# Sixteen of 238 edge groups gathered from x before the table exists, on one Trainium2 core

## The chip, the cores and the metric

The program runs on one core of a Trainium2 chip. The metric is device time in microseconds (us) of one execution. Engines are named as in the profile: PE (TensorE), ACT (ScalarE), DVE (VectorE), POOL (GpSimd), SP (SyncE, which here only issues DMAs); PEld is PE's weight load.

## The reference, cut to what matters

There are N = 12500 nodes with 256 features and 212500 edges sorted by destination (100000 drawn edges in both directions and one loop per node).

```python
def _L0_gnn_ref(x, edge_index, W_gcn, b_gcn, W_V):
    H = l2_normalize_rows(x)
    XW = H @ W_gcn
    deg = segment_sum(1, dst);  norm = rsqrt(deg)[src] * rsqrt(deg)[dst]
    z_local = segment_sum(XW[src] * norm[:, None], dst) + b_gcn
    z_global = beta / n * (H @ (H.T @ H) @ W_V)
    return l2_normalize_rows(relu(z_local + z_global))

xn = layernorm(x)
x = x + _L0_gnn_ref(xn, ...) + _L0_mix_ref(xn[None], ...)[0]   # mix: linear attention, 8 heads of 64
x = x + _L0_ffn_ref(layernorm(x)[None], ...)[0]                # shared MLP + top 2 of 4 experts
```

The sum over edges is linear, so the kernel sums scaled rows of x first and multiplies by W_gcn afterwards. A row's factor `c_` (one number per node) holds the layer norm's scale, the row's norm and the source degree.

## The kernel before, in words

**Opening.** SP loads all of x into SBUF in 14 pieces. DVE, PE and ACT count the degrees from the edge list, ACT and DVE take the statistics of x, and DVE works out the column of factors `c_`. Then ACT and DVE write a table: for each of 98 tiles of 128 nodes the scaled row, split into three bf16 parts (768 numbers, 1536 bytes a row). Two tiles are one step `u` of 49 (`t_scale`, `rest` L1462, `t_second`, `third` L1467); seven slots of SBUF hold steps, and SP writes each to DRAM (L957). POOL does nothing but its first memsets until all 49 writes are in (`table_written`).

**Gathers.** An edge group is 7 tiles of 128 edges. `pool_group` (L262) gathers the 7 x 128 source rows of a group from the table with 7 indirect DMAs into one of two slots of `G`. It waits until the group before last has been summed (`s_agg`). DVE builds a one-hot of the destinations (L268), PE sums the group with 42 bf16 matmuls (`pe_group`, L281) into bank 0 or 1, and DVE adds that to `zT` in SBUF (`dve_group_add`, L293). There are 237 such groups and a last short one, 1661 gathers in all.

**Key stage.** For each of the 98 tiles: ACT scales the rows of x, PE transposes them, PE makes keys and values (`pe_kv`, L346), ACT squares them (L354, L357), DVE reduces and normalises (`dve_kv`, L372 to L382), PE accumulates k^T v (`pe_dots`, L392) and the Gram matrix of x (`pe_hth`, L399, L401). PE's order in tile i is: transpose of i+1, keys and values of i, dots of i-1, Gram of i, edge group i. One group is summed per tile.

**Middle and pairs.** `pe_mid` folds the accumulated matrices (four more groups between its steps). Then 49 pairs of tiles take the output projections, norms, gates and experts, with two to four groups per pair placed by a written pattern (`PAT`, `END`). This part is not touched except that group numbers shift by 16.

Each engine works in order, and so does each DMA queue's issuer: an instruction of SP that waits holds all behind it.

## Time and profile before

| | us |
|---|---|
| median of 3 runs (lowest, highest) | 2395.38 (2393.96, 2400.26) |
| profiled execution, its own time | 2396.74 |
| its span | 2394.5 |
| PE busy, share | 1916.1, 80% |
| POOL busy, share | 1604.0, 67% |
| DVE busy, share | 1357.5, 57% |
| ACT busy, share | 981.2, 41% |
| DMA, mean | 169 GB/s |

Busy time counts instructions only; an engine's waits for a semaphore and the steps between instructions are not in it. POOL's gather instruction is the making of its descriptors, the bytes move later. Matmul ends are modelled. The granted clock of PE is given as a share of 2.4 GHz.

### The profile page before, as it was taken

What the parts mean: (1) busy time and instruction counts of PE and PEld (TensorE: products, weight loads), DVE (VectorE), ACT (ScalarE), POOL (GpSimd) and SP (SyncE); (2) the same over time, 40 slices, a digit from 0 to 9 for tenths busy, and PEclk for the clock granted to TensorE, in tenths of its full rate; (3) what the DMA queues carried; (4) which work ended last, traced back from release to release, by engine and by line L of the source; (5) the groups of instructions that cost most, each with busy time, mean ns of one, the idle gap of its engine ahead of it and who ended that gap; (6) DMA issues with size and microseconds to landing.
All of it is one profiled execution on the core that took longest, in us unless ns stands there. A gap on an engine that the chain in (4) does not pass through costs nothing.

```text
span 2394.5 us, 52121 instructions
## 1 busy us (share of the span) xinstructions
PE 1916.1 (80%) x16720; PEld 1371.4 (57%) x16720; DVE 1357.5 (57%) x4694; ACT 981.2 (41%) x2520; POOL 1604.0 (67%) x1669
## 2 busy tenths in 40 slices
PE   3107878888878887875898999999999999898877
PEld 3104555555555555554666666666766666666655
DVE  6895444444444444442566666666666666666544
ACT  8893333334333333331343343334434333343323
POOL 0007777777777777777777777777777777777770
PEclk9999999989998999987999999999999999999989
DMA  8186555565555655555566566666566665666650
GB/s 263 39 309 193 171 163 168 163 172 168 164 170 164 170 168 166 170 163 160 168 172 179 172 172 176 174 174 175 170 173 175 175 173 171 170 180 172 173 168 15
DMA packets 181081, 405.87 MB, mean 169 GB/s; under 512 B 34036, under 2 KB 100639, under 8 KB 180879
## 3 DMA queue, kind: packets, MB, share of 16 engines
q0 software_dynamic: 106304, 326.67, 48.6%
q1 hardware_dynamic: 74574, 76.76, 9.9%
q8 instruction: 95, 1.56, 0.3%
q14 instruction: 108, 0.88, 0.1%
HBM read 371.23 MB, written 32.07 MB: 168 GB/s over the span
## 4 chain that ended last, share of the span: by engine, by line
POOL 48%; issue 22%; PE 16%; DVE 6%; ACT 4%; DMA 4%; DVEq 0%; SPq 0%; POOLq 0%; ACTq 0%
POOL G L262 48%; PE bank L658 4%; DMA G<-table,sidx 3%; PE bank L281 3%; PE bank L526 2%; ACT arena L1131 2%; DVE arena L1462 1%; DVE G L1467 1%; PE bank L809 1%; PE bank L777 1%; PE bank L784 1%; PE bank L647 1%; PE bank L519 1%; ACT arena L1118 1%; PE bank L806 1%
## 5 line engine op out<-in xcount | busy, mean ns | idle before, releaser
L262 POOL DMA_INDIRECT G<-table,sidx x1661 | 1603.2, 965 | 727.9 <-issue 708.1
L281 PE MATMUL bank<-oh,G 128*128 128x64 bf16 x9966 | 377.0, 202 | 290.7 <-DMA G<-table,sidx 290.7
L281 PEld LDWEIGHTS bank<-oh,G 128*128 128x128 bf16 x9966 | 351.5, 104 | 345.3 <-DMA G<-table,sidx 273.2
L346 PE MATMUL bank<-wkv,arena 128*128 128x512 f32 x784 | 386.3, 639 | 0.0
L658 PE MATMUL bank<-arena,w 128*128 128x256 f32 x1176 | 288.8, 397 | 0.0
L372 DVE TENSOR_REDUCE arena<-arena 128x16 f32<-128x1024 f32 x98 | 119.6, 1220 | 262.8 <-ACT arena L357 262.8
L658 PEld LDWEIGHTS bank<-arena,w 128*128 128x128 f32 x1176 | 229.5, 199 | 57.7 <-issue 25.0
L346 PEld LDWEIGHTS bank<-wkv,arena 128*128 128x128 f32 x784 | 159.3, 215 | 160.1 <-issue 160.1
L667 ACT ACTIVATE arena<-bank,hb 128x256 f32<-128x256 f32 x294 | 123.0, 469 | 271.0 <-PE bank L658 270.8
L526 PE MATMUL bank<-mp,arena 128*128 128x512 f32 x392 | 186.3, 598 | 0.0
L293 DVE TENSOR_TENSOR zT<-zT,bank 128x128 f32 x238 | 68.4, 287 | 162.0 <-PE bank L281 112.6
L268 DVE TENSOR_TENSOR oh<-dloc,iota_w 128x448 bf16<-128x448 bf16 x238 | 147.7, 620 | 10.3 <-issue 10.3
L354 ACT ACTIVATE arena<-bank 128x512 f32<-128x512 f32 x98 | 58.5, 597 | 176.4 <-PE bank L346 176.4
L392 PEld LDWEIGHTS bank<-arena 128*128 128x128 f32 x784 | 102.9, 191 | 48.3 <-issue 46.4
L336 ACT ACTIVATE arena<-bank 128x256 f32<-128x256 f32 x98 | 37.5, 383 | 203.7 <-PE bank L329 203.7
L298 DVE SCALAR_TENSOR_TENSOR arena<-arena 128x8 f32<-128x8 f32 (+2 forms) x199 | 33.4, 168 | 153.1 <-ACT arena L604 78.9
L519 PE MATMUL bank<-wg,arena 128*128 128x256 f32 x392 | 111.2, 408 | 5.1 <-issue 5.1
L809 PE MATMUL bank<-w,arena 128*128 128x256 f32 x392 | 112.4, 410 | 0.0
L392 PE MATMUL bank<-arena 128*128 128x128 f32 x784 | 103.4, 275 | 1.7 <-DVE arena L382 1.7
L526 PEld LDWEIGHTS bank<-mp,arena 128*128 128x128 f32 x392 | 72.0, 194 | 50.9 <-issue 48.0
L357 ACT ACTIVATE arena<-bank 128x512 f32<-128x512 f32 x98 | 58.5, 597 | 102.1 <-PE bank L346 102.1
L617 ACT ACTIVATE arena<-arena 128x256 f32<-128x256 f32 x98 | 53.5, 593 | 109.3 <-DVE arena L597 109.3
(241 smaller groups left out, 2808.8 us busy)
## 6 DMA issues: line engine op xcount, KB each, us to landing
G<-table,sidx POOLq DMA_INDIRECT x1661
arena<-in_x SPq DMA_DIRECT2D x194, 128.0 KB, 3.4
table<-G SPq DMA_DIRECT2D x49, 384.0 KB, 2.5
out_rows<-arena SPq DMA_DIRECT2D x97, 128.0 KB
zT<-in_x SPq DMA_DIRECT2D x13, 896.0 KB, 11.3
wkv<-in_w_kvT SPq DMA_DIRECT2D x1, 1024.0 KB, 6.4
arena<-in_dst_t SPq DMA_DIRECT2D x1, 830.5 KB, 4.7
sidx<-in_src_t SPq DMA_DIRECT2D x1, 830.5 KB, 6.7
```

The costliest lines, as they stand in the source:

```text
L262: pool.indirect_dma_start(G[:, s * K + j, :], None, table, bass.IndirectOffsetOnAxis(ap=sidx[:, n:n + 1], axis=0)).then_inc(S[f"gat{s}"], 16)
L268: nc.vector.tensor_tensor(oh[:, s, 0:k, :], dloc[:, ds(g * K, k)].unsqueeze(2).to_broadcast([P, k, W]), iota_w[:, :].unsqueeze(1).to_broad ...
L281: last = nc.tensor.matmul(AGG[s][:, c, :], G[:, s * K + j, o_:o_ + P], oh[:, s, j, :], start=(j == 0 and part == 0 and c == 0), stop=(j == ...
L293: nc.vector.tensor_tensor(win, win, AGG[s], ALU.add).then_inc(S["acc"], 1)
L346: last = nc.tensor.matmul(pb[bank][:, :], ttk[:, s, c, :], wkv[:, c, half * INNER:(half + 1) * INNER], start=(c == 0), stop=(c == 1))
L372: nc.vector.tensor_reduce(msum, sq, AX, ALU.add).then_inc(ch, 1)
L392: last = nc.tensor.matmul(pb[4][:, h * P:h * P + P], vs[:, s, h * P:h * P + P], ks[:, s, h * P:h * P + P], start=False, stop=False, skip_g ...
L519: nc.tensor.matmul(pb[2][:, t * D:t * D + D], ag[:, t, c * P:c * P + P], wg[:, c, :], start=(c == 0), stop=(c == 1))
L526: last = nc.tensor.matmul(pb[3 + t][:, :], ttf[:, t, c * P:c * P + P], mp[:, c, :], start=(c == 0), stop=(c == 1))
L658: last = nc.tensor.matmul(H1PS[m], w1[:, c, m, :], uT[:, c, :], start=(c == 0), stop=(c == 1))
L667: nc.scalar.activation(h1[:, m, :], H1PS[m], ACT.Relu, bias=hb[:, m:m + 1]).then_inc(S["h1e"], 1)
L809: last = nc.tensor.matmul(OPS[t], h2[:, 1 + r, o_:o_ + P], w3[:, 1 + r, :], start=False, stop=(r == 1))
```

## The change

- **A new source for groups 0 to 15.** POOL gathers their 112 edge tiles (`NSE`) straight from x (fp32, 1 KB a row) before it turns to the table. They land three at a time (a chunk, 38 in all) in one of three slots of `land`, which shares its memory with the weights `w1` and `w3`; SP writes each chunk to `stash` in DRAM. POOL waits for a slot's write before it fills it again.
- **SP's order.** The first 24 chunks (`BEFORE`) are written ahead of the first table write; the other 14 come one after every third table write. The loads of `w1` and `w3` come after the last. A second small table, `srow`, gets the low 7 bits of the source numbers.
- **The factor by lookup.** In the key stage, for each stashed group, DVE compares the broadcast low bits with the partition number (a 128x896 one-hot, `dve_stash_who`), PE multiplies it with `c_` as three bf16 parts `c3` (21 matmuls of 98 columns, `pe_stash_look`), and DVE picks the column by the high bits and sums along it (7 instructions, `dve_stash_scale`). The factor goes into the destination one-hot, in fp32 (`dve_stash_onehot`), and PE sums the raw rows with 14 fp32 matmuls of 64 columns (`pe_stash_sum`).
- **Twelve tiles are one body.** In a body ten tiles sum a gathered group and two (the 6th and the 12th) a stashed one. Eight bodies and two more tiles make the 98, so the key stage takes 82 gathered groups instead of 98. The lookup's results lie in bank 0 (or 1), the same bank that the group of the body's 3rd (9th) tile sums into.
- **Clearing.** `zT` is cleared 16 tiles ahead, the first 16 tiles by one memset. The three matrices of the middle (`sp_mid`) are loaded after the key stage's x instead of ahead of it.

```diff
-NWEIGHTS = 18
+NWEIGHTS = 13
+NLATE = 5
+NS = 16
+NSE = NS * K
+BT = 12
+SCH = 3
+LANDS = 3
+BEFORE = 24
...
+        def pool_stash(pool, n):
+            t, k = SCHUNKS[n]
+            slot = n % LANDS
+            wait(pool, S[f"so{slot}"], n // LANDS * 16)
+            stand(pool)
+            for j in range(k):
+                pool.indirect_dma_start(land[:, slot, j, :], None, x,
+                                        bass.IndirectOffsetOnAxis(ap=sidx[:, t + j:t + j + 1], axis=0)
+                                        ).then_inc(S[f"sg{slot}"], 16)
+
+        def sp_stash(sp, n):
+            t, k = SCHUNKS[n]
+            slot = n % LANDS
+            sp.wait_ge(S[f"sg{slot}"], n // LANDS * (16 * SCH) + 16 * k)
+            stand(sp)
+            sp.dma_start(stash[:, t:t + k, :], land[:, slot, 0:k, :]).then_inc(S[f"so{slot}"], 16)
...
+        def dve_stash_who(dve, n):
+            dve.wait_ge(S["s_src"], n * 16 + 16)
+            wait(dve, S["s_oh"], 2 * n)
+            nc.vector.tensor_scalar(ohT, srcB.rearrange("p (n k) -> p k n", k=K), pcol, None,
+                                    ALU.is_equal).then_inc(S["s_ohT"], 1)
+
+        def pe_stash_look(pe, n, bank, ks, added):
+            pe.wait_ge(S["s_ohT"], n + 1)
+            if 0 in ks:
+                wait(pe, S["acc"], added)
+            else:
+                pe.wait_ge(S["s_c"], n * K + ks[0])
+            for at_, k in enumerate(ks):
+                for v in range(3):
+                    last = nc.tensor.matmul(pb[bank][:, at_ * NT:at_ * NT + NT], ohT[:, k, :], c3[:, v, :],
+                                            start=(v == 0), stop=(v == 2))
+            last.then_inc(S["s_lk"], 1)
+
+        def dve_stash_scale(dve, n, bank, ks):
+            dve.wait_ge(S["s_lk"], 2 * n + (1 if 0 in ks else 2))
+            for at_, k in enumerate(ks):
+                nc.vector.scalar_tensor_tensor(lkj[:, k, :], iota[:, 0:NT], shi[:, ds(n * K + k, 1)],
+                                               pb[bank][:, at_ * NT:at_ * NT + NT], ALU.is_equal, ALU.mult,
+                                               accum_out=csrc[:, k:k + 1]).then_inc(S["s_c"], 1)
...
+        def pe_stash_sum(pe, n, slot, added):
+            pe.wait_ge(S["s_raw"], n * 16 + 16)
+            pe.wait_ge(S["s_oh"], 2 * n + 2)
+            pe.wait_ge(S["acc"], added)
+            for k in range(K):
+                for c in range(2):
+                    last = nc.tensor.matmul(AGG[slot][:, c, :], raw[:, k, c * P:c * P + P], ohc[:, k, :], ...)
...
             for to, of in early:
                 sp.dma_start(to, of).then_inc(S["weights"], 16)
-            sp.dma_start(sidx[:, :], src_t).then_inc(S["sidx"], 16)
+            sp.dma_start(sidx[:, NSE:ET], src_t[:, NSE:ET]).then_inc(S["sidx"], 16)
+            sp.dma_start(pcol, c_iota.rearrange("o n -> n o"), allow_slow_non_contiguous=True).then_inc(S["s_pc"], 16)
+            stored = 0
+            while stored < BEFORE:
+                if stored == BEFORE // 2:
+                    sp.wait_ge(S["s_lo"], 6)
+                    sp.dma_start(srow.rearrange("g (p k) -> p g k", k=K), ...).then_inc(S["s_row"], 16)
+                sp_stash(sp, stored)
+                stored += 1
             for u in range(NU):
...
                 sp.wait_ge(S["t_lo"], u + 1)
                 sp.dma_start(table[u * UT * P:(u + 1) * UT * P, :]..., tb[:, u % SLOTS, :, :]).then_inc(t_out[u % SLOTS], 16)
+                if u % 3 == 2 and stored < len(SCHUNKS):
+                    sp_stash(sp, stored)
+                    stored += 1
+            sp_stash_written(sp)
+            for to, of in last:
+                sp.dma_start(to, of).then_inc(S["late_w"], 16)
...
+            pool.wait_ge(S["sidx0"], 16)
+            for n in range(len(SCHUNKS)):
+                pool_stash(pool, n)
...
-                for g in range(NG + 1):
+                for g in range(NG + 1 - NS):
                     pool_group(pool, g, size_of(g))
...
                     pe_kv(pe, i, s)
+                    if stashed and at_ in (1, 2):
+                        pe_stash_look(pe, n, look, LOOK[at_ - 1], b * 10 + a * 5 + 1)
                     if not constant(i, 0):
                         pe_dots(pe, i - 1, 1 - s)
                     pe_hth(pe, i, s)
-                    if grouped:
-                        pe_group(pe, i, it, s)
+                    if gathered:
+                        if at_ == 0:
+                            wait(pe, S["s_acc"], n)
+                        if stashed and at_ == 2:
+                            pe.wait_ge(S["s_c"], n * K + K)
+                        pe_group(pe, *gathered)
+                    elif stashed:
+                        pe_stash_sum(pe, n, into, b * 10 + a * 5 + 4)
```

SP's order in the opening, before: the index list (`sidx`), then the table's writes (`table<-G`), with weights after every fourth from the ninth on.

```order
L948 DMA sidx<-in_src_t 128x1661
L957 DMA table<-G 128x2x768 x8
L955 DMA wkv<-in_w_kvT 128x2x1024
L957 DMA table<-G 128x2x768 x4
L955 DMA wg<-in_w_gcn 128x2x256
```

And in the changed kernel, at the same place (`stash<-w` is the write of one landed chunk, since `land` shares the memory of the weights):

```order
L1096 DMA sidx<-in_src_t 128x1549
L1097 DMA arena<-in_c_iota 128x1
L344 DMA stash<-w 128x768 x12
L1102 DMA srow<-arena 128x16x7
L344 DMA stash<-w 128x768 x12
L1114 DMA table<-G 128x2x768 x3
L344 DMA stash<-w 128x768
L1114 DMA table<-G 128x2x768 x3
L344 DMA stash<-w 128x768
L1114 DMA table<-G 128x2x768 x2
L1112 DMA wkv<-in_w_kvT 128x2x1024
```

Twenty-four chunk writes now stand ahead of the first table write, and one after every third.

PE's order in one tile of the key stage, before (`L329` transposes, `L346` keys and values, `L392` dots, `L399` and `L401` Gram, `L281` the group's sum; names in brackets are the semaphores waited for):

```order
L329 MATMUL bank<-ident,arena 128x128 [waits s_tt,s_td]
L329 MATMUL bank<-ident,arena 128x128
L346 MATMUL bank<-wkv,arena 128x512 [waits s_tt]
L346 MATMUL bank<-wkv,arena 128x512
L346 MATMUL bank<-wkv,arena 128x512 [waits s_vs]
L346 MATMUL bank<-wkv,arena 128x512
L392 MATMUL bank<-arena 128x128 [waits s_vs,s_ks]
L392 MATMUL bank<-arena 128x128 x3
L399 MATMUL bank<-arena 128x256
L401 MATMUL bank<-arena 128x128
L281 MATMUL bank<-oh,G 128x64 [waits s_oh,s_gat1]
L281 MATMUL bank<-oh,G 128x64 x41
```

In the changed kernel, the third tile of a body from its second lookup (`L376`) on; `s_g_ch` is the semaphore that the text calls `s_c`, `s_g_e` is `s_ohT`, and `L514`, `L521`, `L523`, `L313` are the former `L392`, `L399`, `L401`, `L281`:

```order
L376 MATMUL bank<-arena 128x98 [waits s_g_ch,s_g_e]
L376 MATMUL bank<-arena 128x98 x5
L514 MATMUL bank<-arena 128x128 [waits s_vs,s_ks]
L514 MATMUL bank<-arena 128x128 x3
L521 MATMUL bank<-arena 128x256
L523 MATMUL bank<-arena 128x128
L313 MATMUL bank<-oh,G 128x64 [waits s_oh,s_acc,s_gat0,s_g_ch]
L313 MATMUL bank<-oh,G 128x64 x41
```

The lookup stands between keys and dots, and the group's sum has got a wait for `s_g_ch`, the semaphore of the column picks. On DVE those picks stand behind the tile's whole normalisation (`L504` is the former `L382`, `L384` the picks, `L326` the group's add):

```order
L504 TENSOR_TENSOR arena<-bank,arena 128x512 [waits s_dots,s_chain_kv]
L384 SCALAR_TENSOR_TENSOR arena<-iota,arena,bank 128x98 [waits s_g_sum]
L384 SCALAR_TENSOR_TENSOR arena<-iota,arena,bank 128x98
L281 TENSOR_LOAD base_i [waits s_acc,s_agg,s_zclear]
L326 ISA
L326 TENSOR_TENSOR zT<-zT,bank 128x2x64
```

Before, nothing stood between the former `L382` and the read of `base_i`.

## Rows read from the trace of the kernel before

**Rows 1.** The page: the chain that ended last, and two groups of instructions.

```profile
POOL 48%; issue 22%; PE 16%; DVE 6%; ACT 4%; DMA 4%; DVEq 0%; SPq 0%; POOLq 0%; ACTq 0%
...
L262 POOL DMA_INDIRECT G<-table,sidx x1661 | 1603.2, 965 | 727.9 <-issue 708.1
L281 PE MATMUL bank<-oh,G 128*128 128x64 bf16 x9966 | 377.0, 202 | 290.7 <-DMA G<-table,sidx 290.7
```

**Rows 2.** Timeline of POOL: start us, us, what, idle before.

```profile
182.80 1.09 POOL L262 DMA_INDIRECT G<-table,sidx  x1 [181.52 <-issue]
184.19 2.14 POOL L262 DMA_INDIRECT G<-table,sidx  x1 [0.30 <-issue]
...
2331.46 0.95 POOL L262 DMA_INDIRECT G<-table,sidx  x1 [0.30 <-issue]
```

**Rows 3.** Timeline of PE, a tile at the full clock, then one after idling.

```profile
212.69 1.40 PE L281 MATMUL bank<-oh,G 128*128 128x64 bf16 x42 [1.96 <-DMA G<-table,sidx]
213.93 0.42 PE L329 MATMUL bank<-ident,arena 128*128 128x128 f32 x2
...
218.94 0.38 PE L401 MATMUL bank<-arena 128*128 128x128 f32 x2
221.50 1.54 PE L281 MATMUL bank<-oh,G 128*128 128x64 bf16 x42 [2.17 <-DMA G<-table,sidx]
222.85 0.66 PE L329 MATMUL bank<-ident,arena 128*128 128x128 f32 x2
...
229.41 0.38 PE L401 MATMUL bank<-arena 128*128 128x128 f32 x2
```

**Rows 4.** Waits from 300 to 1065 us: who, for what, total, times, longest.

```profile
PE bank L281 <- DMA G<-table,sidx: 146.0, 82, 4.8
```

**Rows 5.** Timeline of SP's queue in the opening.

```profile
45.98 0.47 SPq L948 DMA_DIRECT2D sidx<-in_src_t  x1
110.91 10.12 SPq L957 DMA_DIRECT2D table<-G  x8
...
146.13 33.20 SPq L957 DMA_DIRECT2D table<-G  x25
```

**Rows 6.** Windows: us, PE, PEld, DVE, ACT, POOL busy, PEclk, DMA share, GB/s.

```profile
12.00:40.00 28.00, 12.08 (x128) 10.80 (x128) 22.19 (x134) 27.75 (x84) 0.00 (x0) 1.00 1.10 349
60.00:110.00 50.00, 9.99 (x108) 8.41 (x108) 42.59 (x136) 41.27 (x93) 0.00 (x0) 1.00 0.00 1
130.00:150.00 20.00, 1.11 (x3) 0.93 (x4) 19.91 (x43) 20.00 (x46) 0.00 (x0) 1.00 1.00 344
300.00:1090.00 790.00, 635.66 (x5584) 433.17 (x5585) 362.39 (x955) 293.35 (x678) 589.19 (x613) 0.91 0.59 167
```

**Rows 7.** Timeline of DVE: 98 columns, table steps, a long instruction, a tile's normalisation.

```profile
109.31 0.26 DVE L1478 SCALAR_TENSOR_TENSOR cb<-stat,c 128x98 f32<-128x98 f32 x1
...
146.82 0.67 DVE L1467 TENSOR_TENSOR G<-arena,G 128x512 bf16<-128x512 f32 x1
147.43 0.86 DVE L1462 SCALAR_TENSOR_TENSOR arena<-zT,c,G 128x256 f32<-128x256 f32 x2
148.22 0.68 DVE L1467 TENSOR_TENSOR G<-arena,G 128x512 bf16<-128x512 f32 x1
...
183.22 2.29 DVE L1497 TENSOR_TENSOR wkv<-wkv,arena 128x2048 f32<-128x2048 f32 x1
...
604.86 1.22 DVE L372 TENSOR_REDUCE arena<-arena 128x16 f32<-128x1024 f32 x1 [2.53 <-ACT arena L357]
...
608.46 0.69 DVE L382 TENSOR_TENSOR arena<-bank,arena 128x512 f32<-128x512 f32 x1
```

**Rows 8.** Timeline of PE: the tile of that normalisation, and fp32 matmuls of 4 columns.

```profile
604.03 1.05 PE L392 MATMUL bank<-arena 128*128 128x128 f32 x8
...
605.36 0.39 PE L401 MATMUL bank<-arena 128*128 128x128 f32 x2
...
1520.89 0.95 PE L647 MATMUL bank<-gw,arena 128*128 128x4 f32 x8
```

**Rows 9.** The page: a DMA's size, median us from issue to landing.

```profile
table<-G SPq DMA_DIRECT2D x49, 384.0 KB, 2.5
```

More of the change, by code:

```diff
@@ L73 @@
 NRC = 3
-NWEIGHTS = 18
+NWEIGHTS = 13
+NLATE = 5
+NS = 16
+NSE = NS * K
+ZA = 16
+BT = 12
+NB = NT // BT
+SCH = 3
+SCHUNKS = [(t, min(SCH, NSE - t)) for t in range(0, NSE, SCH)]
+LANDS = 3
+BEFORE = 24
 def limits_hold():
@@ new lines, in sp_stash, with sp_stash_written, sp_stash_sources @@
+        def sp_stash(sp, n):
[4 more added lines that the diff above has]
+            sp.dma_start(stash[:, t:t + k, :], land[:, slot, 0:k, :]).then_inc(S[f"so{slot}"], 16)
+        def sp_stash_written(sp):
+            for slot in range(LANDS):
+                sp.wait_ge(S[f"so{slot}"], 16 * len(range(slot, len(SCHUNKS), LANDS)))
+        def sp_stash_sources(sp, n):
+            wait(sp, S["s_ohT"], n)
+            stand(sp)
+            sp.dma_start(srcB, srow[ds(n, 1), :].to_broadcast([P, GE])).then_inc(S["s_src"], 16)
@@ new lines, in sp_stash_rows @@
+        def sp_stash_rows(sp, n):
+            wait(sp, S["s_agg"], n)
+            stand(sp)
+            sp.dma_start(raw, stash[:, ds(n * K, K), :]).then_inc(S["s_raw"], 16)
+        def dve_stash_who(dve, n):
[14 more added lines that the diff above has]
+            last.then_inc(S["s_lk"], 1)
@@ new lines, in pe_stash_sum @@
+        def pe_stash_sum(pe, n, slot, added):
[4 more added lines that the diff above has]
+                for c in range(2):
+                    last = nc.tensor.matmul(AGG[slot][:, c, :], raw[:, k, c * P:c * P + P], ohc[:, k, :],
+                                            start=(k == 0 and c == 0), stop=(k == K - 1 and c == 1),
+                                            skip_group_check=True)
+            last.then_inc(S["s_agg"], 1)
@@ L295, in dve_polish, with dve_stash_add @@
+        def dve_stash_add(dve, n, slot, added):
+            dve.wait_ge(S["s_agg"], n + 1)
+            dve.wait_ge(S["acc"], added)
+            b, = first_columns(base_i[0:1, ds(n, 1)], mybir.EngineType.DVE, NPAD)
+            win = zT[:, :, ds(b, W)]
+            nc.vector.tensor_tensor(win, win, AGG[slot], ALU.add).then_inc(S["s_acc"], 1)
         def dve_polish(dve, v, guess, tmp, to, sem_, at_):
@@ L840, in build, with body_of, tiles_in_bodies, body @@
         g_ohb = G[:, 4:8, :].rearrange("p k f -> p (k f)")[:, 0:GD * P].rearrange("p (k n) -> p k n", k=GD)
+        LOOK, SUM = ((0, 1, 2, 3, 4), (5, 6)), {5: 0, 11: 1}
+        def body_of(r):
+            a, at_ = r // 6, r % 6
+            return a, at_, a, 1 - a
+        def tiles_in_bodies(engine, step):
+            def body(b):
+                for r in range(BT):
+                    g = r - r // 6
+                    gathered = (b * 10 + g, b * 5 + g // 2, g % 2) if r % 6 != 5 else None
+                    step(b * BT + r, b * (BT // 2) + r // 2, r % 2, gathered, b, r)
+            body(0)
+            with engine.Fori(1, NB - 2) as b:
+                body(b)
+            body(NB - 2)
+            body(NB - 1)
+            for i in range(NB * BT, NT):
+                g = i - NS
+                step(i, i // 2, i % 2, (g, g // 2, g % 2), NB, i - NB * BT)
         def tiles_in_pairs(engine, step):
@@ L872, in groups_of @@
         def groups_of(b, r):
-            first = GQ1 + sum(PAT[:r])
+            first = GQ1 - NS + sum(PAT[:r])
             return [(b * BG + g, b * (BG // 2) + g // 2, g % 2) for g in range(first, first + PAT[r])]
@@ L880, in groups_of_end @@
                 return []
-            first = GQ1 + NPB * BG + sum(END[:n])
+            first = GQ1 - NS + NPB * BG + sum(END[:n])
             return [(g, g // 2, g % 2) for g in range(first, first + END[n])]
@@ L972, in fast, with tile @@
                     sp_kv_x(sp, s, s)
-                sp_mid(sp)
-                load_kv(0, 0)
-                load_kv(1, 1)
-                with sp.Fori(1, NP - 2) as it:
-                    load_kv(it * 2, 0)
-                    load_kv(it * 2 + 1, 1)
-                for i in range(NT - 4, NT):
-                    load_kv(i, i % 2)
+                sp.wait_ge(S["s_row"], 16)
+                sp_stash_sources(sp, 0)
+                sp_stash_rows(sp, 0)
+                def tile(i, it, s, gathered, b, r):
+                    load_kv(i, s)
+                    if constant(b, NB):
+                        return
+                    if r == 1 and not constant(b, 0):
+                        sp_stash_rows(sp, b * 2)
+                    if r == 2:
+                        sp_stash_sources(sp, b * 2 + 1)
+                    if r == 7:
+                        sp_stash_rows(sp, b * 2 + 1)
+                    if r == 8 and not constant(b, NB - 1):
+                        sp_stash_sources(sp, b * 2 + 2)
+                tiles_in_bodies(sp, tile)
+                sp.wait_ge(S["s_acc"], NS)
+                sp.wait_ge(S["zclear"], NT - ZA + 2)
+                sp_mid(sp)
                 sp.wait_ge(S["hth"], NT)
@@ L1807, in fast @@
                 start_sums()
-                tiles(True)
-                pe_mid(pe, lambda n: turn(NT + n))
+                pe.wait_ge(S["s_c3"], 4)
+                tiles(tiles_in_bodies)
+                pe_mid(pe, lambda n: turn(NT - NS + n))
                 for t in range(2):
@@ L1843, in general @@
                 start_sums()
-                tiles(False)
+                tiles(tiles_in_pairs)
                 pe_mid(pe, lambda n: None)
```

151 lines of the change are left out of this document (108 added, 43 removed), and 3 rows, old and new, of the table S.

## The prediction

> **What bounds the kernel now.** I read the chain that ended last first. Almost half of it is POOL at its gather line L262, and most of "issue" is the 0.30 us between two gathers [rows 1, 2]. The reader is to see that the share of busy time misleads: PE is the busiest engine, yet it idles 290.7 us in front of L281, all of it for a gather's bytes [rows 1]. POOL starts at 182.80 us, when the table is written, and its last gather starts at 2331.46 [rows 2]: 2148.7 / 1660 = 1.294 us from one to the next, against 0.95 + 0.30 = 1.25 in a clean stretch. So the time is a start of 182.8, a stream of 1661 x 1.294, and 63 us from the last gather to the end of the span at 2394.5. A change is worth what it takes from the start or the stream, less the time for which POOL is then held up.
>
> In the key stage the waits show 146.0 us of PE before L281 over 82 groups, 1.8 us a tile [rows 4]. The timeline of PE has a tile at the full clock: 1.24 us from the group's start to the next transposes and 5.39 us from there to the end of the Gram matmuls, 6.63 in all, where POOL needs 7 x 1.294 = 9.06 for a group [rows 3]. After the idle 2.17 us the same work takes 1.35 + 6.94 = 8.29, since the granted clock falls from 2.4 to 1.2 GHz for part of it; over the stage it is 0.91 of full [rows 3, 6].
>
> The opening is another matter: POOL is free, the DMA engines move 349 GB/s while x loads, 1 GB/s from 60 to 110 us, and 344 again in the table phase [rows 6].
>
> **The part that is removed.** 112 of POOL's table gathers: 112 x 1.294 = 144.9 us less stream. This is the whole gain on offer. The rest of the sum is what is given back.
>
> **The opening, first half.** The index piece lands early, so POOL fills its three slots with 9 gathers at once; their 1.2 MB delay the load of x by 1.2 / 349 GB/s = 3.4 us, and ACT's statistics, which open the chain, by perhaps 1 us. Then POOL stands still, because SP writes no chunk before it has issued all of x and the weights. That is at 45.98 + 0.47 [rows 5], plus the 3.4 and an added DMA: 50 us. Write and landing (2.5 us for the same 384 KB [rows 9]) free slot 0 at 53. Chunks 3 to 23 are 63 gathers at 1.25: 79 us, 132. I add 3 us for what lengthens a gather now and then, and 2 for landing: the first table write goes out at 137 instead of 110.91 [rows 5]. DVE and ACT have filled their seven slots by then and stand still. The DMA engines are not the limit here: a chunk is 0.79 MB in and out, 2.3 us of 3.75.
>
> **The opening, second half.** DVE takes 1.40 us for a step of the table, three steps 4.2 [rows 7]. With a chunk read and a chunk written per three steps, the DMA engines have 5 x 384 KB to move, 1.97 MB or 5.6 us at 349 GB/s. So this phase, DVE's until now, becomes the DMA engines'. Counted in pieces of 384 KB: 49 of table, 3.3 of weights, 15 chunks still to write, 13.3 to read, 81 in all, 31.7 MB, 91 us. The last byte is there at 228, and POOL starts on the table at 229 instead of 182.8: **+46 us**. Bounds: at DVE's pace, with the DMA engines taking all of it in stride, 137 + 42 x 1.40 + 4 = 200, that is +17. From above: each of the 42 later gathers as long as the 2.14 + 0.30 us of the one that ran beside DVE's L1497 [rows 2, 7], 7.3 us a chunk, 14 chunks 102 us: 137 + 102 + 10 + 4 = 253, +70. I take the value from the bytes, since the rows of DMA at a full share are nearest to this mix.
>
> The row bears on a rule. The gather at 184.19 took 2.14 us and ended 0.8 us after the DVE instruction with two SBUF inputs that began at 183.22 [rows 2, 7]. The Trainium skill (SBUF — State Buffer, "Who interferes with whom") says that such an instruction contends with a GpSimd instruction that reads SBUF, and that whoever comes first keeps the ports for its whole length. By that rule, on which this row agrees, both of DVE's instructions in the table phase stand against the gathers moved beside them, and DVE would wait in turn.
>
> **The key stage.** Take half a body, six tiles, from the trace's durations at the full clock. Tiles without their group: 6 x 5.39 = 32.3. Five gathered groups: 5 x 1.24 = 6.2 [rows 3]. Lookup: 42 bf16 matmuls of 64 columns take 1.24, so 21 of 98 columns take 21 x 0.030 x 98 / 64 = 1.0. The raw sum: 14 fp32 matmuls leave 28 records; 8 records of 4 columns take 0.95 and 8 of 128 take 1.05 [rows 8], so 64 columns lie between and 28 x 0.12 = 3.3 (bounds 2.8 and 3.7). That makes 42.8 on PE, under POOL's 5 x 9.06 = 45.3.
>
> But the change adds a wait. In the third tile of the half body PE may not start its group until DVE has picked all seven factors, and DVE does that behind the tile's whole normalisation. That ends at 609.15, 5.1 us after the keys and values (the dots start at 604.03) [rows 7, 8]; two picks of 98 columns at 0.26 to 0.3 make it 5.8 [rows 7]. PE is through with lookup, dots and Gram after 0.3 + 1.7 = 2.0 [rows 8]. It idles **3.8 us**, and behind the waiting group stand the transposes of the next tile, so ACT and DVE wait too. The idle stretch is longer than the 2.17 us after which the clock fell [rows 3]; I charge half of the 1.66 us that such a tile costs, 0.8. So 47.4 us per half body, 16 x 47.4 + 2 x 6.63 = 772 us for the stage, while POOL's 82 groups need 743. PE's path is late by 29: two slots of `G` let POOL run ahead, not more. **+30 us** of POOL standing still. Bounds: 5 if the wait is shorter and the sums run at the low end (44.5 us, and POOL sets the pace again), 96 if a tile costs the mean of the two shown (6.17 and 1.30 for the group: 37.0 + 6.5 + 1.0 + 3.3 + 3.8 = 51.6 us).
>
> What is hidden: DVE gets about 5 us more in six tiles (one compare of 896 elements, seven picks, two one-hots), and it is busy 362 of 790 us now, 4.2 of 9 us a tile [rows 6], so its room is there except for the wait above. The chunk that is read back, 0.9 MB per half body, is 20 GB/s more on 167 with a DMA share of 0.59 [rows 6]. The memset of 16 tiles and the late weights lie behind DVE's and SP's work at the end of the table, which DVE leaves earlier now, being up to seven slots ahead. The middle matrices are loaded two tiles before they are used. The pairs are untouched.
>
> **The sum.** The profiled execution took 2396.74, 1.4 above the median. 2396.7 + 46 - 145 + 30 = 2328, less 1.4: **2326 us**, about 69 us or 2.9% under the median.
>
> **Rivals.**
> - *The opening is nearly free* (+17 instead of +46, because the DMA engines take reads and writes side by side better than the 349 GB/s of a pure load). For it: the table phase has a share of 1.00 at 344 and the load 1.10 at 349, so a full share isn't the top [rows 6]. Against it: nothing in the trace moves more over any length. Time 2297.
> - *The opening costs the ports* (+70): gathers and DVE take turns as in the row of 2.14 us. Against it: in the key stage one-hots of the same kind leave the mean of a gather at 0.965 [rows 1]. Time 2350.
> - *The key stage becomes tile-bound altogether*: picks and one-hots delay each tile's normalisation on DVE, so that PE waits in more tiles than the third. Half a body of 51 us, stalls of 80 to 90. Time 2380. For it: DVE's order puts the picks ahead of the group's add and of the next reduction. Against it: half of DVE's time is idle.
> - *Slower than before: the clock.* Place: every tile of the key stage. If the idle 3.8 us and the thinner fp32 sums keep PE's clock falling as it does now after each idle 2 us, all six tiles cost 6.94 and the groups 1.35: 41.6 + 6.8 + 1.0 + 3.3 + 3.8 = 56.5 us, and 904 + 17 = 921 against 743, a stall of 178. Time 2474. It decides from 51.8 us per half body on, where stall and opening eat the 145. Against it: before, PE idles 1.8 us in every tile, afterwards 3.8 in six.
> - That the gathers aren't saved isn't open: POOL's 1661 become 1549 whatever else happens; that POOL's path is no longer the last one is the third and fourth case.
>
> **How the numbers follow.** Chances: my forecast with its own 2308 to 2352, 0.48; opening free 0.16; ports 0.14; tile-bound 0.12; clock 0.10. Faster by over 0.3% (under 2388; that is about what a measurement of this kernel can tell from no change): the first three, and most of the fourth: 0.84. Within 0.3%: 0.05, the top of the fourth and the foot of the fifth. Slower: 0.11. The range takes in the opening from +17 to +70 with small stalls below (2395 + 17 - 145 + 10 = 2277, rounded to 2280) and the tile-bound case above, 2385, and leaves out the clock.
>
> **What would show it.** The first table write near 137 and the first table gather near 229; a DMA share near 1 between them. POOL's gathers in the opening near 1.25 apart from 53 to 132. In the key stage an idle 3.8 us of PE before every body's third and ninth group, for DVE's picks, and almost none for gathers; POOL held by PE's sums for 30 us in all. The key stage's end 69 us earlier than now, the pairs as long as before. I am wrong if the first table gather comes before 205 or after 250, if PE waits in other tiles, or if the granted clock in the stage is under 0.91.

## The result, and the profile after

| | before | after |
|---|---|---|
| median (lowest, highest), us | 2394.35 (2391.29, 2400.26) | 2386.8 (2385.21, 2392.41) |
| span of the profiled execution | 2394.5 | 2384.9 |
| POOL: first table gather | 182.80 | 228.59 |
| POOL: first gather of the middle | 1067.46 | 1053.85 |
| POOL: last gather | 2331.46 | 2323.80 |
| granted clock, mean | 0.941 | 0.956 |

The ratio is 0.9964, with a 95% interval of 0.995 to 0.9979. The change gains 7.6 us where I had forecast 69, and the time lies 2 us above the top of my range. Three lines of the page, which answer to [rows 1]:

```profile
POOL 26%; PE 16%; issue 13%; DVE 3%; DMA 2%; ACT 1%; DVEq 0%; POOLq 0%; ACTq 0%
...
L294 POOL DMA_INDIRECT G<-table,sidx x1549 | 1509.0, 974 | 607.0 <-issue 481.8
L313 PE MATMUL bank<-oh,G 128*128 128x64 bf16 x9294 | 344.6, 201 | 214.6 <-DMA G<-table,sidx 142.7
```

Before, all but 19.8 us of POOL's idle time was "issue" [rows 1]; now 607.0 less 481.8, or 125.2 us, is something else. Its own waits say what (who, for what: total us, times, longest):

```profile
POOL G L294 <- issue: 481.8, 1468, 3.4
POOL G L294 <- PE bank L313: 105.3, 80, 5.2
POOL w L335 <- DMA stash<-w: 58.0, 16, 36.6
```

Before, the second of these waits was 19.8 us over 49 times. SP's queue in the opening, which answers to [rows 5], and POOL's start on the table:

```profile
49.02 43.86 SPq L344 DMA_DIRECT2D stash<-w  x12
92.93 0.45 SPq L1102 DMA_DIRECT2D srow<-arena  x1
100.86 42.14 SPq L344 DMA_DIRECT2D stash<-w  x12
143.05 2.14 SPq L1114 DMA_DIRECT2D table<-G  x3
...
216.91 8.00 SPq L1114 DMA_DIRECT2D table<-G  x7
```

```profile
228.59 3.05 POOL L294 DMA_INDIRECT G<-table,sidx  x1 [19.86 <-DMA table<-G]
```

The windows that answer to [rows 6] (same columns):

```profile
60.00:110.00 50.00, 9.98 (x108) 8.40 (x108) 43.24 (x135) 40.48 (x92) 35.58 (x38) 1.00 0.67 192
130.00:150.00 20.00, 0.00 (x0) 0.00 (x0) 1.24 (x3) 2.69 (x6) 15.16 (x16) 1.00 0.74 246
150.00:170.00 20.00, 0.00 (x0) 0.00 (x0) 11.79 (x25) 10.91 (x25) 9.08 (x9) 1.00 1.01 356
190.00:210.00 20.00, 0.00 (x0) 0.00 (x0) 17.36 (x37) 16.61 (x38) 11.85 (x12) 1.00 1.05 401
300.00:1000.00 700.00, 623.49 (x5411) 441.25 (x5410) 398.06 (x1130) 286.97 (x664) 468.28 (x487) 0.94 0.61 179
```

**Where the gain went.** I split POOL's gathers by stage: the key stage's (686 before, 574 after), timed from its first gather to the next stage's first, and the 975 of the middle and the pairs.

| us | before | forecast | after |
|---|---|---|---|
| first table gather | 182.8 | 229 | 228.6 |
| key stage | 884.7 | 743 + 30 | 825.3 |
| middle and pairs, to the last gather | 1264.0 | unchanged | 1270.0 |
| from there to the end of the span | 63.0 | unchanged | 61.1 |

The opening cost what I had said. The key stage is the miss: 82 us above POOL's 743 instead of 30. For that stage POOL's time can be added up from its timeline: 1.25 us a gather, gaps that end in PE's sum, other pauses, and what lengthens single gathers. This table is used for every run below.

| POOL in the key stage, us | total | gathers x 1.25 | standing still for PE (times) | other pauses | longer gathers |
|---|---|---|---|---|---|
| before | 884.7 | 857.5 | 0 | 14.3 | 10.8 |
| after | 825.3 | 717.5 | 78.4 (33) | 11.3 | 16.3 |

The columns leave 2 us in pauses too short to list. The 743 of the forecast is 574 gathers at the 1.294 us of the kernel before, which holds such pauses and longer gathers already.

The timeline of PE shows the wait that I had forecast, in the third tile of a half body (L376 is the lookup, L521 and L523 the Gram matmuls, L451 the next transposes):

```profile
509.24 0.43 PE L376 MATMUL bank<-arena 128*128 128x98 bf16 x6
509.51 1.12 PE L514 MATMUL bank<-arena 128*128 128x128 f32 x8
510.46 0.60 PE L521 MATMUL bank<-arena 128*128 128x256 f32 x2
510.90 0.38 PE L523 MATMUL bank<-arena 128*128 128x128 f32 x2
515.56 2.40 PE L313 MATMUL bank<-oh,G 128*128 128x64 bf16 x42 [4.28 <-DVE arena L384]
517.77 0.67 PE L451 MATMUL bank<-ident,arena 128*128 128x128 f32 x2
```

And DVE shows one that I had not. It is the first tile of a body, behind the loop's branch back (L415 adds the last stashed group, L300 builds the next one-hot, L364 is the compare of 896 elements):

```profile
540.73 0.29 DVE L415 TENSOR_TENSOR zT<-zT,bank 128x128 f32 x1 [0.26 <-issue]
546.93 0.63 DVE L300 TENSOR_TENSOR oh<-dloc,iota_w 128x448 bf16<-128x448 bf16 x1 [5.92 <-PE bank L313]
547.48 0.29 DVE L1794 COPY zT<-arena 128x256 f32 x1
547.68 1.82 DVE L364 TENSOR_SCALAR arena<-arena 128x896 bf16<-128x896 f32 x1
```

The bracket names the sum of this tile, which ended 0.3 us before, but the one-hot waits only for the sum before it (`dve_onehot` asks for one group less), and that ended at 531.55. One body earlier the same gap reads `5.49 <-issue`: the one-hot starts at 443.83, and the sum of its tile ends at 443.94.

### The profile page after: what moved, and what is told of

It reads as the page before. It is cut to its first block, busy times and chain, and to the rows that moved or that the text cites. A ratio compares the mean times of both kernels' runs of the same rounds, so it can differ in the third digit from the quotient of the medians.

```text
span 2384.9 us, 51999 instructions
## 1 busy us (share of the span) xinstructions
PE 1921.7 (81%) x16832; PEld 1396.2 (59%) x16832; DVE 1420.2 (60%) x4942; ACT 981.1 (41%) x2520; POOL 1624.9 (68%) x1669
## 3 DMA queue, kind: packets, MB, share of 16 engines
q1 hardware_dynamic: 87006, 113.52, 14.3%
## 4 chain that ended last, share of the span: by engine, by line
POOL 26%; PE 16%; issue 13%; DVE 3%; DMA 2%; ACT 1%; DVEq 0%; POOLq 0%; ACTq 0%
POOL G L294 26%; PE bank L781 3%; PE bank L313 3%; DMA G<-table,sidx 2%; PE bank L468 2%; PE bank L649 1%; PE bank L932 1%; PE bank L900 1%; PE bank L642 1%; PE bank L907 1%; PE bank L770 1%; PE bank L929 1%; PE bank L514 0%; PE bank L749 0%; PE bank L615 0%
## 5 line engine op out<-in xcount | busy, mean ns | idle before, releaser
L294 POOL DMA_INDIRECT G<-table,sidx x1549 | 1509.0, 974 | 607.0 <-issue 481.8
L313 PE MATMUL bank<-oh,G 128*128 128x64 bf16 x9294 | 344.6, 201 | 214.6 <-DMA G<-table,sidx 142.7
L313 PEld LDWEIGHTS bank<-oh,G 128*128 128x128 bf16 x9294 | 327.8, 103 | 257.2 <-issue 123.1
L468 PE MATMUL bank<-wkv,arena 128*128 128x512 f32 x784 | 363.3, 607 | 0.0
L468 PEld LDWEIGHTS bank<-wkv,arena 128*128 128x128 f32 x784 | 147.8, 199 | 146.4 <-issue 146.4
L335 POOL DMA_INDIRECT w<-in_x,sidx x112 | 115.1, 1028 | 92.4 <-DMA stash<-w 58.0
L300 DVE TENSOR_TENSOR oh<-dloc,iota_w 128x448 bf16<-128x448 bf16 x222 | 138.0, 622 | 23.1 <-PE bank L313 12.0
L326 DVE TENSOR_TENSOR zT<-zT,bank 128x128 f32 x222 | 63.6, 287 | 141.0 <-PE bank L313 92.1
L514 PEld LDWEIGHTS bank<-arena 128*128 128x128 f32 x784 | 103.7, 197 | 31.1 <-issue 31.1
L514 PE MATMUL bank<-arena 128*128 128x128 f32 x784 | 109.0, 284 | 0.0
L798 DVE TENSOR_TENSOR arena<-bank,gbB 128x8 f32<-128x8 f32 x49 | 8.2, 167 | 156.8 <-PE bank L770 156.8
```

The source lines that it names most:

```text
L294: pool.indirect_dma_start(G[:, s * K + j, :], None, table, bass.IndirectOffsetOnAxis(ap=sidx[:, n:n + 1], axis=0)).then_inc(S[f"gat{s}"], 16)
L300: nc.vector.tensor_tensor(oh[:, s, 0:k, :], dloc[:, ds((g + NS) * K, k)].unsqueeze(2).to_broadcast([P, k, W]), iota_w[:, :].unsqueeze(1).t ...
L313: last = nc.tensor.matmul(AGG[s][:, c, :], G[:, s * K + j, o_:o_ + P], oh[:, s, j, :], start=(j == 0 and part == 0 and c == 0), stop=(j == ...
L335: pool.indirect_dma_start(land[:, slot, j, :], None, x, bass.IndirectOffsetOnAxis(ap=sidx[:, t + j:t + j + 1], axis=0)).then_inc(S[f"sg{sl ...
L468: last = nc.tensor.matmul(pb[bank][:, :], ttk[:, s, c, :], wkv[:, c, half * INNER:(half + 1) * INNER], start=(c == 0), stop=(c == 1))
L514: last = nc.tensor.matmul(pb[4][:, h * P:h * P + P], vs[:, s, h * P:h * P + P], ks[:, s, h * P:h * P + P], start=False, stop=False, skip_g ...
```

## The experiments

All times are medians of runs beside the kernel before on the same chip (its median was 2394 to 2399 each time). "After" is the changed kernel, 2386.8.

**The picks' wait: lookup and picks ahead of the tile's own work.**

```diff
-                    dve_kv(dve, i, s)
                     if stashed and at_ in (1, 2):
                         dve_stash_scale(dve, n, look, LOOK[at_ - 1])
+                    dve_kv(dve, i, s)
...
-                    pe_kv(pe, i, s)
                     if stashed and at_ in (1, 2):
                         pe_stash_look(pe, n, look, LOOK[at_ - 1], b * 10 + a * 5 + 1)
+                    pe_kv(pe, i, s)
```

> The changed kernel with the lookup ahead of the tile's keys and values on PE, and the picks ahead of the tile's normalisation on DVE, both in the body's 2nd, 3rd, 8th and 9th tile; nothing else moves. Theory A: the 82 us for which POOL falls behind its own pace in the key stage are PE's path, and 4.1 us of its 50.6 per half body are the wait for the picks. Without it half a body is about 46.5, near POOL's 45.3, so POOL falls behind by 20 to 30 instead of 82: 2330 to 2340 us. Rival B: the clock and the fp32 sums bound the stage, and PE would wait elsewhere, for gathers or DVE: 2370 to 2387 us.

Measured: 2380.45 (2378.9 to 2381.54), ratio 0.9937 (0.9921 to 0.9954), within what theory B expected. The wait before the third tile's group is gone, and PE's waits (260 to 1000 us) show what stands in its place:

```profile
PE bank L376 <- DVE zT L326: 47.0, 15, 6.7
PE bank L313 <- DMA G<-table,sidx: 30.5, 17, 4.4
```

The lookup, being earlier, now waits for DVE's add of the group before, whose bank it uses. POOL still stands still for 72.0 us. One wait took the place of another, so this run alone prices neither.

**The loop: the bodies written out.**

```diff
-            with engine.Fori(1, NB - 2) as b:
+            for b in range(1, NB - 2):
                 body(b)
```

> The changed kernel with the loop over bodies 1 to 5 written out, so the key stage has no backward branch. Theory A: DVE's four gaps of 5.5 to 5.9 us at the first tile of bodies 2 to 5 are the branch back over a long body, and the slower tiles inside the loop (51.4 us per half body against 47.8 outside) belong to it too: 10 x 3.6 = 36 us less in the stage, 2351 to 2358 us. Rival B: the gaps come with a DMA that is late or with POOL's own pauses: they stay at the same places and the time stays at 2387.

Measured: 2352.95 (2350.42 to 2355.33), ratio 0.9825 (0.9809 to 0.9842), theory A. POOL's key stage fell from 825.3 to 796.0, its standing still from 78.4 to 45.6.

**The opening alone, and the key stage's added work alone.** The first leaves out all gathers and writes of the stash; the key stage reads rows of x in their place (wrong rows, same sizes). The second keeps the opening and leaves out lookup, picks, one-hots, raw sums and their loads, so that the 6th and 12th tile of a body sum nothing.

```diff
-            sp.dma_start(raw, stash[:, ds(n * K, K), :]).then_inc(S["s_raw"], 16)
+            sp.dma_start(raw, x[0:K * P, :].rearrange("(p k) d -> p k d", k=K)).then_inc(S["s_raw"], 16)
...
-            for n in range(len(SCHUNKS)):
-                pool_stash(pool, n)
```

> The changed kernel without the 112 gathers from x and without the 38 chunk writes; the key stage reads the first 896 rows of x in place of each stashed group, so 16 groups' sums are left wrong and the rest of the work is done. Theory A: the opening's cost is what POOL's first table gather shows, 228.6 against 182.8, and the rest does not change: 2387 - 46 = 2341 us (2336 to 2346). Rival B: a part of the opening's 46 us was hidden, since DVE and PE then wait for POOL less at the start of the tiles: 2350 to 2365 us.

> The changed kernel without lookup, picks, one-hots, raw sums and the reads of the stash in the key stage (the sums of the first 16 groups are left out); opening and the 82 gathered groups in 98 tiles stay. Theory A: POOL's pace sets the stage again, 743 us for 82 groups instead of 825: 2387 - 77 = 2305 to 2315 us. Rival B: PE's own tiles with their clock bound the stage even without the stash's work: 2330 us or more.

Measured: 2341.27 (2339.21 to 2346.59) and 2306.49 (2305.21 to 2308.7). Without the opening the time is 45.5 us less and POOL's key stage is 826.9, as long as with it: the opening costs its +46 and nothing later. Without the added work the time is 80.3 us less and POOL's key stage 751.2, with 11.4 us of standing still. So the added work and its order cost 74 us of key stage; the other 6 us lie in the middle and the pairs, which take 1264.1 us here as in the kernel before. No run leaves out both, so that the two terms add up is not shown: 144.9 less 45.5 and 80.3 would leave a gain of 19 us, and 7.6 were measured.

This kernel without the added work keeps the loop over bodies of twelve tiles, and DVE stands still for at most 0.1 us at its branch. The 74 us therefore hold the gaps of the branch as well.

**The second lookup a tile later.** Two of seven picks move to the 4th tile of a half body, the one-hots to the 5th, so that no group waits for picks of its own tile.

```diff
-                    if stashed and at_ in (1, 2):
-                        dve_stash_scale(dve, n, look, LOOK[at_ - 1])
-                    if stashed and at_ == 3:
+                    if stashed and at_ in (1, 3):
+                        dve_stash_scale(dve, n, look, LOOK[at_ // 2])
+                    if stashed and at_ == 4:
                         dve_stash_onehot(dve, n)
```

PE's second lookup moves with the picks. It then waits for DVE's add of the group before it, and the wait for all seven picks moves from the 3rd tile's group to the 5th's (these lines are left out here).

> The changed kernel with the second lookup and its two picks one tile later (4th and 10th tile of a body) and the one-hots in the 5th and 11th; the first lookup stays behind the keys and values. The group of the 3rd tile then waits only for the first five picks, which are done a tile earlier, so no wait stands on PE's path: in e1_early_picks another had taken its place (2.1 us of PE for DVE's add, 15 times). Theory A: half a body falls by 4 us to 46 or less, and POOL falls behind by 25 to 40 us instead of 82, the four branches back among it: 2330 to 2345 us. Rival B: the two slots of G make POOL stand still for the two tiles between groups whatever PE does before, so that a wait taken away comes back as a wait for gathers: 2365 to 2385 us.

> e5_second_later with the loop over bodies written out as in e2_unrolled. Theory A: both gains add, down to POOL's own pace, which e4_no_stash_work gave as 2306 us: 2306 to 2318 us. Rival B: 2335 to 2350, as e2_unrolled alone.

Measured: 2355.49 (2347.24 to 2363.18) with the loop and 2333.2 (2329.09 to 2337.25) without, ratios 0.9816 and 0.9729. Both lie between the theories, the second 2 us under B's range. Without the loop POOL stands still for 26.4 us (15 times) instead of 45.6. A half body of 43.6 us, PE's own work as forecast, did not appear: but for the first (54.1) and one of 52.9, all take 45.3 to 48.5. PE and POOL in such a half body show why:

```profile
457.43 0.94 POOL L294 DMA_INDIRECT G<-table,sidx  x1 [0.31 <-issue]
...
465.38 0.95 POOL L294 DMA_INDIRECT G<-table,sidx  x1 [0.31 <-issue]
```

```profile
468.47 1.38 PE L313 MATMUL bank<-oh,G 128*128 128x64 bf16 x42 [2.56 <-issue]
```

```profile
487.08 0.94 POOL L294 DMA_INDIRECT G<-table,sidx  x1 [2.54 <-PE bank L313]
```

The seven gathers from 457.43 to 465.38 are those of the 5th tile's group (counted from the stage's first gather). The last ends at 466.33 and PE's group starts 2.1 us later. From tile 12 to 58 every group of a half body's 5th tile starts 2.1 to 2.3 us after its last gather ended; those of the 4th tile start 2.6 after, on average over all sixteen half bodies, where the kernel after has 7.5. Here PE waits for POOL. Behind this wait PE's granted clock is 0.72 from 469 to 475 us, and the next tile's keys and values take 5.16 us instead of 3.60. Then comes the tile with the stashed sum, in which no slot of `G` comes free, and POOL stands still 2.54 us for PE at 487.08. So the two engines take turns at waiting, although PE by itself would need 43.6 us and POOL 45.3. That the two slots of `G` are the reason is read from these rows; no run had a third slot.

**The opening's balance: 15 chunks ahead of the table, one behind every second write.**

```diff
-BEFORE = 24
+BEFORE = 15
...
-                if u % 3 == 2 and stored < len(SCHUNKS):
+                if u % 2 == 1 and stored < len(SCHUNKS):
```

The write of `srow` stays behind the 12th chunk.

> The changed kernel with 15 chunks instead of 24 written ahead of the table, and one after every second table write instead of every third; the same bytes. Theory A: from 143 us on the opening is held by the DMA engines' rate, and between 50 and 143 they move 190 to 250 GB/s, so a table that starts at 111 uses free time: the first table gather comes at 205 to 212 instead of 228.6, 2365 to 2372 us. Rival B: POOL's pace and SP's order set it, and each table write now waits for a chunk: 2387 us or more.

> e6_later_unrolled with e7's order of SP. Theory A: the start and the key stage are independent, since POOL's stream begins when the table is done: the sum of the gains, 2290 to 2300 us. Rival B: less than half of e7's gain is left, 2305 or more.

Measured: 2377.94 (2372.66 to 2379.27), ratio 0.9923, and combined with the unrolled bodies and the later lookup 2326.98 (2324.75 to 2333.47), ratio 0.9716 (0.97 to 0.9733). The first lies between the theories. The second has B's number but not its condition: by the medians 6.2 of the first run's 8.9 us are left. A's number was too low because both gains had been forecast too large. How independent start and key stage are stays rough, since the 6.2 us are small against ranges that overlap (2329.09 to 2337.25 without the earlier table). The combination is clearly faster than the kernel before and the kernel after. The table starts at 113.06 instead of 143.05, yet the first table gather comes at 217.62, 11 us earlier and not the 17 to 24 of theory A. From 130 to 210 us the DMA engines have a share of 0.99 to 1.03 at 362 to 372 GB/s. Nine chunks of 0.79 MB went into that phase: (31.7 + 7.1) MB at 366 GB/s are 106 us, and from 113 on that is 219. The phase is the DMA engines', as forecast; what the earlier start buys is only the share of 0.60 to 0.74 that they had from 110 to 150 us.

**Whose branch?** First, the five bodies written out on DVE alone, then on all but DVE.

> The kernel after, with the five looped bodies of the key stage written out on DVE alone; PE, ACT and SP keep their loop. Theory A: what the loop costs is DVE's branch back over a body of twelve tiles (5.5 to 5.9 us, four times, with the waits that follow it), so this gives most of what unrolling every engine gave (2353): 2353 to 2362 us, no DVE gap above 4.5 us ahead of the one-hot of a body's first tile. Theory B: the branch of PE or ACT has its own delay that DVE's only covers, or the gain came from the 0.11 us per tile by which PE is slower in the loop: 2368 to 2387.

> The complement: the five bodies written out on PE, ACT and SP, looped on DVE alone. Theory A: DVE's branch remains and with it most of the cost: 2374 to 2384 us, with the four DVE gaps of 5.5 to 5.9 us still there; only the 0.11 us per tile of PE's loop (60 tiles, 7 us) goes. Theory B: the branch of PE or ACT is the cost: 2353 to 2365.

Measured: 2358.66 (2354.24 to 2362.45), ratio 0.9831 (0.9814 to 0.9849), and 2376.25 (2374.3 to 2383.66), ratio 0.9921 (0.99 to 0.9942). Both are theory A. POOL's key stage is 801.4 and 815.3. DVE's waits (260 to 1050 us) still have this line with DVE looped, and no line for L300 with DVE unrolled:

```profile
DVE oh L300 <- issue: 21.0, 4, 5.4
```

Of the loop's 29 us in the key stage, writing out DVE alone gives 24 (825.3 less 801.4), and writing out the others as well as DVE gives 19 more than writing out the others alone (815.3 less 796.0). So DVE's loop accounts for 19 to 24.

**What makes the branch dear?** Four kernels without any of the change. In the kernel before, DVE's loop over the key stage has one pair of tiles in a body, run 46 times. Only this loop is rewritten.

```diff
-                with dve.Fori(1, NP - 2) as it:
-                    kv(it * 2, it, 0)
-                    kv(it * 2 + 1, it, 1)
+                with dve.Fori(1, 8) as b:
+                    for p in range(6):
+                        kv(b * 12 + (2 * p - 10), b * 6 + (p - 5), 0)
+                        kv(b * 12 + (2 * p - 10 + 1), b * 6 + (p - 5), 1)
```

> The kernel before, without any of the change; only DVE's loop over the key stage is written with six pairs (twelve tiles) in a body, run seven times, instead of one pair run 46 times. The same instructions in the same order. Theory A: the branch back over a long body costs DVE 5.5 us by itself, whatever the body holds: six gaps of 5 to 6 us ahead of L268, where the kernel before has 46 of at most 0.3 us. The time moves little, 2395 to 2415, as PE has 1.8 us a tile of slack before POOL's path is touched. Theory B: the gaps after the change come from the stashed work around the branch: no gap over 1 us ahead of L268, time as before within 0.3%.

> As the other, with three pairs (six tiles) in DVE's body, run fifteen times. Theory A with a length that decides: gaps of at most 0.3 us if six tiles still count as a short body, 14 gaps of 5 to 6 us if they already count as long; which of the two, I can't say from the rows. Theory A with a cost in proportion to the length: 14 gaps of about 2.5 us. Theory B: none over 1 us.

> The kernel before with seven pairs (fourteen tiles) in DVE's body, run six times. Twelve tiles of the kernel before are 315 instructions of DVE in the program's listing and showed no gap over 0.4 us; the twelve tiles after the change are 370 and showed 5.4; these fourteen are 367. Theory A (the branch costs once the body is longer than some length between 315 and 370): five gaps of 5 to 6 us ahead of L268, or none if the length lies just above 367. Theory B (it was the stashed work, or where the body lies): none over 1 us here and none in the body of twenty tiles.

> As the other, with ten pairs (twenty tiles, 523 instructions) in DVE's body, run four times. Theory A: three gaps of 5 to 6 us ahead of L268. Theory B: none over 1 us, and then why DVE stands still at the branch after the change stays open.

All four take the time of the kernel before (ratios 1.0005, 0.9989, 1.0006, 1.0003, each interval with 1 in it). What DVE waits ahead of the one-hot L268 doesn't stay the same. Its lines, in the order two tiles (the kernel before), six, twelve, fourteen, twenty:

```profile
DVE oh L268 <- issue: 10.3, 45, 0.3
```

```profile
DVE oh L268 <- issue: 4.9, 14, 0.4
```

```profile
DVE oh L268 <- issue: 2.1, 6, 0.4
```

```profile
DVE oh L268 <- issue: 18.4, 5, 3.9
```

```profile
DVE oh L268 <- issue: 9.6, 3, 3.3
```

The bodies have 56, 159, 315, 367 and 523 instructions of DVE in the program's listing. In the traces, which also hold the waits and register operations of DVE's sequencer, they are 59, 170, 338, 394 and 562 from one branch back to the next. Up to 315 a branch back leaves 0.2 to 0.4 us, at 367 all five leave 3.5 to 3.9, at 523 all three 3.2 to 3.3. The work in the tiles is the same, so the stashed work is not needed for the gap. It comes with the length, as a step between 315 and 367; where a body lies in the program was not varied by itself. My first theory (any body of twelve tiles pays 5.5) fell with the third line, the one in proportion to length with the second. The body after the change has 370 (407 in the trace), and the one without the added work, which shows no gap, 336 in the trace: each on its side of the step. Why the kernel after pays 5.4 to 6.1 and not 3.9 was not tested. In the kernel before the step costs no time that can be measured, which fits PE's slack of 1.8 us a tile there.

The Trainium skill (Runtime: NRT & Kernel Launch, "Instruction fetch mechanics") says that an engine reads its program ahead in order and holds only two blocks of it, and that a taken branch to code outside them stands until that is fetched. The traces agree with this rule in kind: short bodies pay 0.2 to 0.4 us, long ones 3.2 us and more. No run here shows the fetch itself as the cause.

## Why the prediction was wrong

**Right: the frame.** POOL's start, its stream and its tail make the time, in every run; middle and pairs took 6 us more than before and the tail 2 less, neither of which I had in the sum. Without the added work the 6 us are gone; what makes them stayed open. The gain is 112 gathers, and what is given back is the opening and POOL's standing still.

**Right: the opening, +46.** Measured 228.6 against 229, and 45.5 us by the run without it. Within it errors cancel, so that the value comes out to 0.4 us is luck. The first table write went out at 143.05, not 137. The first chunk's write took 6.8 us to land and POOL went on at 56.64, not 53. The write of `srow` at 92.93, priced at nothing, took 8.0 us to land, and the next stash write comes 7.9 us behind it instead of 3.75 (3.1 to 8.2 in the other runs):

```profile
srow<-arena SPq DMA_DIRECT2D x1, 56.0 KB, 8.0
```

POOL then waits 2.98 us for a slot at 105.42. After that the DMA engines moved up to 401 GB/s with reads and writes mixed, where I had taken 349; 143 to 228.6 is 85.6 us instead of 91. The port rival is out: the stash's gathers take 1.03 us on average, 0.06 more than the others before [rows 1], 7 us in all. The 42 of the table phase take 1.07, the longest 1.69, and DVE's two instructions there take 0.479 and 0.689 us, where they took 0.473 and 0.679 before: DVE hardly waited in turn.

**Right: the parts of a half body.** Outside the loop, half bodies of the kernel after take 47.8 us (48.7 once) against the forecast 47.4. A tile takes 6.62 (6.63), the lookup 0.66 + 0.27 (1.0), the raw sum 3.07 (3.3), the wait for picks 4.1 (3.8; 61.2 us over 15 in the stage), and the low clock behind it adds 1.0 (0.8).

**Wrong: the term "+30 us of POOL standing still" in the key stage.** The stage took 82 us more than the 743, of which 78.4 are standing still. I multiplied the half body by 16 as if all sixteen were alike. The timeline of PE gives them one by one:

| half bodies | forecast | measured | too few |
|---|---|---|---|
| the first | 47.4 | 55.2 | 8 |
| five outside the loop | 237 | 240.1 | 3 |
| ten in the loop | 474 | 514.3 | 40 |

That is 51 of the 52 us missing. In the loop, four tiles behind a branch back take 12.0 to 13.5 us instead of 7.5, together 21. The rest of the 40 is in small pieces: 0.11 us a tile (60 tiles, 7 us; it goes when PE is unrolled), 0.3 in the third tile, and up to 1.4 in the fourth, where the keys and values took 5.18 us at a granted clock of 0.66 (365 to 370 us) instead of 3.60. The step that failed is the one on what is hidden: I wrote that DVE has room for about 5 us more in six tiles and named only the wait for the picks. I priced the body's instructions and not the loop that holds them; the change had grown DVE's body from 2 tiles to 12, and that was in the diff. Written out, the key stage takes 796.0 us, so the loop accounts for 29 of the 52 us; the first half body's 8 and about 1 us in each of the others are the rest.

In the first half body the first two tiles take 12.6 and 9.0. There a second term priced at nothing shows, the memset of the first 16 tiles of `zT`, which I had called hidden:

```profile
236.77 3.47 DVE L1799 MEMSET zT<- 128x4096 f32 x1 [0.80 <-issue]
```

```profile
237.09 4.44 POOL L294 DMA_INDIRECT G<-table,sidx  x1 [0.30 <-issue]
```

The gather beside it takes 4.44 us instead of 0.95 and ends 1.3 us after the memset. In the run with the table started earlier the memset begins inside a gather, which takes 5.43 us and again ends 1.3 after it. With the first gather's 3.05, POOL's start is 4.3 us longer than before. No run leaves the memset out, so its share of the 8 us is not shown.

**The rivals.** The first ("the opening is nearly free") had a reason that was partly right, as more than 349 GB/s was moved, and a price that was not: +46, not +17. The third ("tile-bound altogether", half a body of 51, stalls of 80 to 90, 2380) came out in its numbers: 51.4 us in the loop, a standing still of 78 to 82, 2386.8. Its reason did not: PE's waits for DVE from 260 to 1000 us are nearly all the third tile's, and the second line is that of the tiles behind a branch. Over the stage the clock did not fall, 0.94 against 0.91 before, though it did behind single waits, as above.

```profile
PE bank L313 <- DVE arena L384: 61.2, 15, 4.3
PE bank L376 <- DVE zT L326: 13.1, 4, 3.6
```

**What undoing it gives.** Without the loop the time goes from 2387 to 2353, with the later picks to 2333, with the table started 30 us earlier to 2327. POOL's key stage goes from 825.3 to 796.0 and 777.5; without any added work it is 751.2, so 26 us of it are not undone by any of these. The second of these steps was forecast at 35 to 47 and the third at 16 to 18: each time the next limit stood close behind (the two slots of `G`, as far as the rows show; the DMA engines' bytes).

## What to carry to other kernels

Price a loop along with its body: when a change unrolls several steps into one body, count the body's instructions on every engine, and look in the trace for a gap ahead of the first instruction of a body that is marked "issue", or put down to something that the instruction does not wait for. A stall per half body times sixteen only holds where every half body runs alike; the timeline of the start, of the branches and of the end belongs in the sum. And where two engines hand each other two buffers, a tile that takes no buffer makes both wait, so the slower engine's own time is a floor that most rounds miss (45.3 us here, where most half bodies took about 47.4).

## What the runs showed of the hardware that I had not expected

- A branch back on DVE costs 0.2 to 0.4 us for bodies of 56 to 315 instructions and 3.2 to 3.9 us for 367 and 523; 5.4 to 6.1 in the kernel after, at 370.
- A gather beside DVE's memset of 128 x 4096 (3.47 us) took 4.44 us instead of 0.95, and 5.43 where it had begun 0.66 us before the memset; both ended 1.3 us after it.
- The DMA engines move up to 401 GB/s with table writes, stash writes and gathers side by side, against 349 for the pure load of x [rows 6].
- 56 KB written in 2048 pieces of 28 bytes took 8.0 us to land, where a stash chunk of 384 KB took 3.3.
- A compare of 128 x 896 with a strided operand took 1.82 us on DVE, and a pick of 98 columns with its sum 0.24 from one to the next.
